# Four shared-expert tiles moved ahead of the expert units, and the final additions shared out anew

**Trace summary.** The page is one execution under the profiler, slowest core; times in us unless marked ns, Lnnn a source line. Parts: engine busy times, 40 slices in busy tenths (PEclk is TensorE's granted clock), DMA queues, the critical chain, the costliest instruction groups (busy, mean ns, idle before and its releaser), DMA issues.

```text
span 697.2 us, 16817 instructions
## 1 busy us (share of the span) xinstructions
PE 658.7 (94%) x4658; PEld 618.8 (89%) x4659; DVE 522.2 (75%) x1072; ACT 391.5 (56%) x1245; POOL 440.3 (63%) x519
## 2 busy tenths in 40 slices
PE   8988999999999999867999999999999999999994
PEld 7877898888898888857999999999999999999993
DVE  4887877889987987788998766666666666666775
ACT  4976878777787778736554443444434444444441
POOL 4835555745587777673464277767777777775295
PEclk9999999999999999988999999999999999999999
DMA  8201353255457887426621355544444444455596
GB/s 253 39 9 38 129 191 101 89 161 175 120 130 145 168 139 139 112 83 133 148 62 41 77 76 71 75 74 75 73 70 73 71 75 75 73 100 99 140 396 235
DMA packets 77044, 79.03 MB, mean 113 GB/s; under 512 B 21738, under 2 KB 70228, under 8 KB 76980
## 3 DMA queue, kind: packets, MB, share of 16 engines
q1 hardware_dynamic: 56932, 53.66, 30.0%
q0 software_dynamic: 15760, 18.96, 16.8%
q10 hardware_dynamic: 4288, 5.64, 2.4%
HBM read 47.22 MB, written 31.01 MB: 112 GB/s over the span
## 4 chain that ended last, share of the span: by engine, by line
PE 64%; DMA 10%; ACT 8%; DVE 7%; issue 5%; POOL 4%; SPq 0%; ACTq 0%; DVEq 0%; POOLq 0%
PE ps L1331 51%; DMA slots_scratch<-record,slot 7%; PE ps L1540 4%; ACT prob L816 3%; PE ps L1396 2%; PE ps L1532 2%; POOL slots_scratch L719 2%; PE ps L1377 2%; DMA xin<-in_x 1%; DVE hmax L1108 1%; PE ps L1435 1%; DMA xrow<-xn_scratch,slots 1%; PE ps L1362 1%; ACT pTh L853 1%; DMA wk_raw<-in_L_xattn_Wk 1%
## 5 line engine op out<-in xcount | busy, mean ns | idle before, releaser
L776 POOL DMA_INDIRECT acc_scratch<-yrow,slots x71 | 113.0, 1591 | 67.1 <-ACT yrow L982 55.7
L982 ACT ACTIVATE yrow<-ps,slots 128x256 f32<-128x256 f32 x71 | 33.7, 474 | 147.6 <-PE ps L1331 147.6
L1331 PE MATMUL ps<-AU,pTh 128*128 128x256 f32 x512 | 101.2, 290 | 0.0
L1254 DVE TENSOR_TENSOR uv<-ps,b 128x704 f32<-128x704 f32 x71 | 63.3, 892 | 47.1 <-PE ps L1331 47.1
L1331 PE MATMUL ps<-w13h,uxTh 128*128 x284 | 97.7, 344 | 0.0
L1331 PE MATMUL ps<-AU,xTh 128*128 128x512 f32 x256 | 95.6, 418 | 0.0
L719 POOL DMA_INDIRECT slots_scratch<-record,slot x64 | 69.1, 1080 | 38.1 <-DMA slots_scratch<-record,slot 24.9
L1331 PE MATMUL ps<-w13h,uxTl 128*128 x284 | 91.6, 323 | 0.0
L1331 PE MATMUL ps<-w13l,uxTh 128*128 x284 | 91.3, 322 | 0.0
L769 POOL DMA_INDIRECT xrow<-xn_scratch,slots x71 | 70.3, 991 | 27.3 <-issue 20.1
L1331 PEld LDWEIGHTS ps<-AU,pTh 128*128 128x128 f32 x512 | 82.3, 191 | 0.0
(11 more groups left out here) (239 smaller groups left out, 1969.4 us busy)
## 6 DMA issues: line engine op xcount, KB each, us to landing
sums<-acc_scratch SPq DMA_DIRECT2D x16, 512.0 KB, 11.4
w_raw<-in_L_ffn_w SPq DMA_DIRECT2D x16, 352.0 KB, 4.5
xin<-in_x SPq DMA_DIRECT2D x32, 128.0 KB, 2.7
xres<-in_x SPq DMA_DIRECT2D x32, 128.0 KB, 3.0
acc_scratch<-x SPq DMA_DIRECT2D x32, 128.0 KB, 2.4
xn_scratch<-xn SPq DMA_DIRECT2D x32, 128.0 KB, 2.9
xn2T_scratch<-xn2T SPq DMA_DIRECT2D x32, 128.0 KB, 4.1
xrow<-xn2T_scratch SPq DMA_DIRECT2D x32, 128.0 KB, 4.0
```

What stands on the lines that cost most here:

```text
L776: pool.indirect_dma_start(acc_dram[u % 2], bass.IndirectOffsetOnAxis(ap=slots[:, u, 0:1], axis=0), yrow[:, m % YRING, :], None, compute_op ...
L982: act.activation(yrow[:, y, :], ps[:, 6 + m % 2, 0:D], ACT.Copy, scale=slots[:, bass.ds(u, 1), 1].bitcast(F32)).then_inc(y_ok, 1)
L1254: dve.tensor_tensor(uv[:, :, :], ps[:, 1 + 2 * p:3 + 2 * p, 0:H], bias, ALU.add).then_inc(bias_ok, 1)
L1331: last = pe.matmul(out, stationary(k, a), moving(k, b), start=(k == 0 and i == 0 and not begun), stop=(k == n - 1 and i == len(PARTS) - 1) ...
```

**Starting point.**

| what | value |
|---|---|
| time, median of 3 (range) | 704.18 us (702.06 to 705.72) |
| profiled execution, own time | 698.92 us |
| its span | 697.2 us |
| busy share PE / PEld / DVE / ACT / POOL | 94 / 89 / 75 / 56 / 63 % |
| chain that ended last: PE / DMA / ACT / DVE / issue / POOL | 64 / 10 / 8 / 7 / 5 / 4 % |
| GB/s in the last two of 40 slices | 396, 235 |

**Computes.**

```python
scores = softmax(xf @ gate_w.T); _, idx = top_k(scores + gate_b, 2)
rw = zeros((T, E)).at[arange(T)[:, None], idx].add(take_along_axis(scores, idx))
h  = silu((einsum('td,edh->teh', xf, w1) + b1) * (einsum('td,edh->teh', xf, w3) + b3))
y  = einsum('te,ted->td', rw, einsum('teh,ehd->ted', h, w2) + b2)
z  = silu((xf @ sw1 + sb1) * (xf @ sw3 + sb3)) @ sw2 + sb2
out = x + y + z          # xf is layernorm(x), D=256, H=352, E=8
```

**Modification.** NA becomes 24, so 24 shared tiles stand in front of the units and 8 behind. VectorE adds the accumulators of quads 3 and 4, GpSimd those of the other six; loads and stores get orders of their own, and VectorE's additions are spread over rows. The loads of the expert biases (`b13`) are put between the loads of shared rows. The first shared tile's first product, and the high and low rows of tiles 0 and 1, move into the drain of attention. In the last steps the transposes of the hidden rows go ahead of the second product, and the last tile but one has its hidden rows in the buffers `uxTh` and `uxTl`.

```diff
@@ -52,7 +52,7 @@
     YRING = 4
     FLIGHT = 3
     QUAD = 4
-    NA = 20
+    NA = 24
     NB = NT - NA
     R0, R1 = NA, NA + NU
     RD = R1 + NB - QUAD
@@ -457,12 +457,20 @@
 
             return 1 + [k == kind and a <= j < a + n for k, a, n in w_plan].index(True)
 
-        early_quads = [NA // QUAD, NT // QUAD - 1] + list(range(NA // QUAD + 1, NT // QUAD - 1))
-        sum_order = early_quads + [q for q in range(NT // QUAD) if q not in early_quads]
+        load_order = [6, 7, 3, 4, 0, 1, 2, 5]
+        store_order = [6, 0, 3, 1, 4, 2, 5]
+        dve_quads = [3, 4]
+        sum_order = [q for q in load_order if q not in dve_quads]
 
         def summed(q):
 
             return sum_order.index(q) + 1
+
+        def hidden_of(t):
+
+            if isinstance(t, int) and t == NALL - 2:
+                return tuple(a[:, :, :].rearrange("p a d -> p (a d)")[:, 0:H3] for a in (uxTh, uxTl))
+            return hTh[:, :], hTl[:, :]
 
         def s_bank(p):
             return (1, 6)[p]
@@ -570,10 +578,6 @@
             sp.wait_ge(O_ok, NT)
             sp.wait_ge(lg_ok, NT)
             sp.wait_ge(x2_ok, NT)
-            for e in range(E):
-                for i, b in enumerate((b1, b3)):
-                    sp.dma_start(b13[:, e, i * H:(i + 1) * H],
-                                 b[e, :].rearrange("(a h) -> a h", a=1).to_broadcast([P, H])).then_inc(b13_in, 16)
             def unit_slots(u):
                 wait(sp, slots_in[u % RING], 16 * (u // RING))
                 row = sp.value_load(unit_row[0:1, u:u + 1], min_val=0, max_val=(BLOCKS - 1) * P)
@@ -581,6 +585,11 @@
 
             for t in range(RING, NA):
                 shared_x(t)
+                e = t - RING
+                if e < E:
+                    for i, b in enumerate((b1, b3)):
+                        sp.dma_start(b13[:, e, i * H:(i + 1) * H],
+                                     b[e, :].rearrange("(a h) -> a h", a=1).to_broadcast([P, H])).then_inc(b13_in, 16)
             sp.wait_ge(eid_ok, 1)
             for i in range(FLIGHT):
                 sp.wait_ge(scat_out[i], 16 * len(range(i, TOP * NT, FLIGHT)))
@@ -593,16 +602,18 @@
             sp.wait_ge(y_out[1], 16 * len(range(1, NU, 2)))
             for m in range(YRING):
                 sp.wait_ge(shared_row_out[m], 16 * len(range(m, NA, YRING)))
-            for q in sum_order:
+            for q in load_order:
                 b, j = divmod(q * QUAD, TPB)
                 for i in range(2):
                     sp.dma_start(sums[:, i, q, :, :], acc_tiles[i][:, b, j:j + QUAD, :]).then_inc(sums_in[q], 16)
-            for q in range(NT // QUAD - 1):
+            for q in store_order:
                 b, j = divmod(q * QUAD, TPB)
-                if q < NA // QUAD:
+                if q in dve_quads:
+                    sp.wait_ge(out_ok, 2 + dve_quads.index(q))
+                elif q < NA // QUAD:
                     sp.wait_ge(both_ok, summed(q))
                 else:
-                    sp.wait_ge(out_ok, q - NA // QUAD + 1)
+                    sp.wait_ge(out_ok, 1)
                 sp.dma_start(out_tiles[:, b, j:j + QUAD, :], sums[:, 0, q, :, :]).then_inc(all_out, 16)
             for i in range(QUAD):
                 sp.wait_ge(last_ok, i + 1)
@@ -930,6 +941,11 @@
                 tile_step(s, par)
                 for n in high_at.get(s, ()):
                     high13(n // KD, n % KD)
+                t = s - (NT + 3)
+                if t in (0, 1):
+                    act.wait_ge(O_ok, NT)
+                    act.wait_ge(xrow_in[t], 16)
+                    act.activation(uxTh[:, t, :], xrow[:, t, :], ACT.Copy).then_inc(uxTh_ok, 1)
                 if s == 9:
                     act.wait_ge(sw_in, 80)
                     act.activation(ws13h[:, :, :], ws13[:, :, :], ACT.Copy).then_inc(sw_hi, 1)
@@ -989,7 +1005,7 @@
                         wait(act, Y_ok, t + 1)
                         act.activation(zrow[:, t - R1, :], ps[:, 6 + m % 2, 0:D], ACT.Copy).then_inc(z_row_ok, 1)
                 t = s
-                if has(t, NALL):
+                if has(t, NALL) and not (isinstance(s, int) and s < 2):
                     p = m % 2
                     if is_routed(t, routed):
                         wait(act, X_ok, t - R0 + 1)
@@ -1002,16 +1018,19 @@
                 t = s - 3
                 if has(t, NALL):
                     wait(act, H_ok, t + 1)
-                    wait(act, Y_ok, t)
-                    act.activation(hTh[:, :], ps[:, 5, 0:H3], ACT.Copy).then_inc(hTh_ok, 1)
+                    if isinstance(t, int) and t == NALL - 2:
+                        act.wait_ge(UV_ok, NALL)
+                    else:
+                        wait(act, Y_ok, t - 1 if isinstance(t, int) and t == NALL - 1 else t)
+                    act.activation(hidden_of(t)[0], ps[:, 5, 0:H3], ACT.Copy).then_inc(hTh_ok, 1)
                 t = s - 2
                 if has(t, NALL):
                     p = m % 2
                     wait(act, z_ok, t + 1)
                     act.activation(hid[:, p, 0:H], hid[:, p, 0:H], ACT.Silu).then_inc(h_ok, 1)
-                if isinstance(s, int) and 1 <= s < 1 + E // 2:
-                    high2(2 * s - 2)
-                    high2(2 * s - 1)
+                if isinstance(s, int) and 2 <= s < 2 + E // 2:
+                    high2(2 * s - 4)
+                    high2(2 * s - 3)
                 if isinstance(s, int) and 8 <= s < 8 + E - EARLY13:
                     high13(s - 8 + EARLY13, 0)
                     high13(s - 8 + EARLY13, 1)
@@ -1206,6 +1225,10 @@
                               chosen[:, :, :], gv[:, :, 0:n], rank[:, :, :])
                 for n in low_at.get(s, ()):
                     low13(n // KD, n % KD)
+                t = s - (NT + 3)
+                if t in (0, 1):
+                    dve.wait_ge(uxTh_ok, t + 1)
+                    dve.tensor_tensor(uxTl[:, t, :], xrow[:, t, :], f32(uxTh[:, t, :]), ALU.subtract).then_inc(uxTl_ok, 1)
 
             def low13(e, k):
                 wait(dve, w13_hi, KD * e + k + 1)
@@ -1216,7 +1239,9 @@
                 flat = [a[:, e, :, :].rearrange("p c d -> p (c d)") for a in (w2l, w2_raw, w2h)]
                 dve.tensor_tensor(flat[0], flat[1], f32(flat[2]), ALU.subtract).then_inc(w_lo, 1)
 
-            unit_low_at = {15: (10,), 16: (11,), 17: (12,), 18: (13,), 19: (14, 15)}
+            z_rows = {R1 + 5: (0,), R1 + 6: (1,), R1 + 7: (2, 3)}
+            sum_rows = {R1 + 5: (0,), R1 + 6: (1,), R1 + 8: (2, 3), R1 + 9: (4, 5), R1 + 10: (6, 7)}
+            unit_low_at = {15: (10,), 16: (11,), 17: (12,), 18: (13,), 19: (14,), 20: (15,)}
             dve.wait_ge(small_in, 80)
             steps(NT, 2, 6, begin_step, begun=3)
 
@@ -1237,8 +1262,12 @@
                 t = s - 3
                 if has(t, NALL):
                     wait(dve, hTh_ok, t + 1)
-                    wait(dve, Y_ok, t)
-                    dve.tensor_tensor(hTl[:, :], ps[:, 5, 0:H3], f32(hTh[:, :]), ALU.subtract).then_inc(hTl_ok, 1)
+                    if isinstance(t, int) and t == NALL - 2:
+                        dve.wait_ge(UV_ok, NALL)
+                    else:
+                        wait(dve, Y_ok, t - 1 if isinstance(t, int) and t == NALL - 1 else t)
+                    high, low = hidden_of(t)
+                    dve.tensor_tensor(low, ps[:, 5, 0:H3], f32(high), ALU.subtract).then_inc(hTl_ok, 1)
                 t = s - 1
                 if has(t, NALL):
                     p = (m + 1) % 2
@@ -1250,6 +1279,8 @@
                     else:
                         bias = bs13[:, :].rearrange("p (a h) -> p a h", a=2)
                     wait(dve, UV_ok, t + 1)
+                    if isinstance(t, int) and t == 0:
+                        dve.wait_ge(xn2_ok, NT)
                     wait(dve, z_ok, t)
                     dve.tensor_tensor(uv[:, :, :], ps[:, 1 + 2 * p:3 + 2 * p, 0:H], bias, ALU.add).then_inc(bias_ok, 1)
                     wait(dve, bias_ok, t + 1)
@@ -1260,14 +1291,19 @@
                 if isinstance(s, int) and s in unit_low_at:
                     for n in unit_low_at[s]:
                         low13(n // KD, n % KD)
-                q = s - NALL + NT // QUAD - 2 if isinstance(s, int) else -1
-                if NA // QUAD <= q < NT // QUAD - 1:
-                    z0 = (q - NA // QUAD) * QUAD
-                    row = sums[:, 0, q, :, :].rearrange("p a d -> p (a d)")
+                for z in z_rows.get(s, ()) if isinstance(s, int) else ():
+                    q, i = divmod(NA + z, QUAD)
                     dve.wait_ge(both_ok, summed(q))
-                    dve.wait_ge(z_row_ok, z0 + QUAD)
-                    dve.tensor_tensor(row, row, zrow[:, z0:z0 + QUAD, :].rearrange("p a d -> p (a d)"),
-                                      ALU.add).then_inc(out_ok, 1)
+                    dve.wait_ge(z_row_ok, z + 1)
+                    last = dve.tensor_tensor(sums[:, 0, q, i, :], sums[:, 0, q, i, :], zrow[:, z, :], ALU.add)
```

(44 more changed lines are left out.)

**Outcome.** Change in run time: +0.99%.

The change made the kernel slower: 711.68 us median (708.27 to 714.50) against 704.88 us (702.06 to 707.43) for the kernel before in the same comparison, a ratio of 1.0099 with a 95% interval of 1.0062 to 1.0135, or 6.8 us.

The account below looks back on a forecast made before the run. The end was taken as set by the chain of last scatter-add, read-back, GpSimd's adds and stores. Tail +5.9, wait -1.1, front +0.3 gave +5.1 us, shaded to +4.5: 708.7 us, range 704.0 to 712.5.

Parts of the forecast that it names:

- The front and the start of the chain: Four more tiles run ahead of the last expert unit, so the accumulator read-back starts 4 x 3.32 = 13.3 us later.
- 0.8 us won in front: Before the units: 1.1 us of waiting for the first gathered unit goes, 0.3 us is lost to later routing.
- 24 instead of 32 row additions: In the tail, GpSimd adds 24 row blocks instead of 32, which by its 27.5 us saves 6.9 us.
- 2 us of waiting for data: In GpSimd's add chain: VectorE's two quads are loaded between GpSimd's second and third, an estimated 2 us of waiting.
- one quad and four rows: Stores left after GpSimd's last add, instead of three quads and four rows: an estimated 2.5 us less.
- neither VectorE nor the drain (TensorE's last tiles) outlasts GpSimd: In the tail, VectorE's early wait and the last three tiles' drain were both to finish no later than GpSimd.
- the 5.1 us of the sum: Whole kernel: +5.9 us tail, -1.1 us wait, +0.3 us routing; shaded to +4.5 for a smoother add chain.
- some 5 us too early: In the tail, VectorE meets its first accumulator rows only some 5 us after its place in the order; TensorE must wait.
- a better drain of the last three tiles: At TensorE's end, the better drain was to roughly pay for its wait of some 5 us for VectorE.
- The first tile's product in the drain of attention: Gains little: it runs ahead of the last tile's transposes, so routing starts later; 0.3 us of loss counted.
- The wait of 1.1 us for the first gathered unit: In front of the expert units: this wait goes, as routing is now hidden, saving 1.1 us.

**Why the prediction was right in direction and size, and which step failed.**

The forecast was 708.7 us, slower, in a range of 704.0 to 712.5; 711.68 us was measured. The main cause of the outcome is that the four tiles moved in front no longer cover the chain behind the last expert unit (scatter-add, read-back of both accumulators, additions, stores). From the last scatter-add to the end the kernel before takes 45.4 to 45.7 us; with four tiles of 3.32 us less over it, 32.2 us would have been needed to break even. The changed kernel took 42.4 and 42.9 us, a loss of 10 to 11 us. With VectorE's additions one to three steps later it took 39.1 and 40.4 us, with 24 tiles in front and nothing else changed 40.0 us, a loss of 7 to 8 us. So about 7 to 8 us come from the move and about 3 us from VectorE's additions standing so early that it waits for their data and TensorE waits for it. The times agree: beside a kernel before of 701.1 us the changed kernel was 1.56% slower, 10.9 us, and with the later additions, beside one of 699.35 us, 0.99%, 6.9 us. Their intervals (8.4 to 13.5 and 4.3 to 9.5 us) overlap, so the split rests on the traces.

Sharing out the additions could hardly have saved it. Read-back and stores move 12.6 MB (23 transfers of 512 KB and 4 of 128 KB). With the later additions the DMA moved 405 to 419 GB/s from 684 to 703 us; at 410 GB/s the 12.6 MB take 30.7 us, and the first load was issued 3.7 us after the last scatter-add. That is 34.4 us as an estimate from this trace, more than the 32.2 us.

- The front and the start of the chain: the read-back was to start 13.3 us later less 0.8 us won in front, GpSimd's 24 instead of 32 row additions were to save 6.9 us, and 2 us of waiting for data were to come on top. GpSimd was to end 7.6 us later and ended 7.9 us later. That nearness is in part luck: the read-back started 12.6 us later, but the new wait for data was 4.9 us, and the additions took 18.3 us and not 20.6. With 24 tiles in front and all 32 rows on GpSimd the additions took 24.6 us instead of 27.5, and the tail of 40.0 us lies between the 39.1 and 40.4 us with two quads on VectorE; giving the quads away won nothing that shows.
- After GpSimd's last addition one quad and four rows were to remain for the stores instead of three quads and four rows, an estimated 2.5 us less: this step failed. From GpSimd's last addition to the end it took 9.2 us, not 5.3, against 7.8 before. The prediction held that neither VectorE nor the drain (TensorE's last tiles) outlasts GpSimd. VectorE finished its second quad at 699.04 us, 1.7 us after GpSimd's end at 697.33, and the in-order store queue had that quad in front of two more; the last row of the last tile was added at 700.30 us. The 3.9 us missed here are most of the gap between the 5.1 us of the sum and the 9.3 us by which the two traces differ. With the additions later, GpSimd ended last again, and 6.2 us were left after it.
- VectorE was to meet its first accumulator rows some 5 us too early: right, 5.3 us by its own two waits and 5.3 us on TensorE. That a better drain of the last three tiles roughly pays for it was wrong: TensorE's last product ended 35.7 and 37.1 us after the last scatter-add, with 24 tiles in front and nothing else changed 28.0 us. With the new drain and VectorE's additions later it was 26.5 and 31.4 us. Not foreseen was that TensorE came back at half clock, a granted 0.50, and the next tile took 5.05 us instead of 3.33. By the Trainium skill, page "TensorE: Matmul & The Clock Gate", Part 1, the default state is the throttled one and activity releases it; the trace agrees, with full clock again from 684 us.
- Also not foreseen: two row additions of VectorE took 1.70 to 1.83 us while GpSimd was adding, and 0.75 us right after it had stopped. The Trainium skill, page "SBUF — State Buffer", section "Who interferes with whom", says that a VectorE instruction with two SBUF inputs contends with a GpSimd instruction that reads SBUF; the trace agrees. The kernel before added four rows with one instruction of 128x1024. Beside GpSimd's additions that took 1.74 to 1.77 us, about as long as two instructions of one row each after the change:

```profile
681.01 1.77 DVE L1269 TENSOR_TENSOR sums<-sums,zrow 128x1024 f32<-128x1024 f32 x1
```

- The first tile's product in the drain of attention was to gain little: right. The last tile's transposes moved from 310.50 to 313.93 us, and with that product taken out again the stretch from the drain to the first gathered unit was 88.9 us, the same as with it on that chip (90.4 to 90.8 us in three other traces with it). Overlooked was that the rest of the new front slows the routing. Its last record is scattered 74.4 to 77.2 us after the gate product of the last tile but one in the six traces with the new front or most of it, 66.5 to 72.5 us in the four with the old one, and 70.7 us in one with the bias loads spread and nothing else changed. With 24 tiles in front this is hidden; with 20 tiles TensorE waited 9.9 us.
- The wait of 1.1 us for the first gathered unit was to go: right for the two traces, but the size was taken from one execution. In two further traces of the same program it was 0.8 and 6.5 us. On a chip where the kernel before took 712.47 us, 24 tiles alone were within 0.1% of it (interval 0.24% below to 0.41% above). That the kernel before waited long there, and that the move paid for itself by hiding this wait, is argued, since it has no trace from there.

The two traces of the first comparison differ by 9.3 us, the timed medians by 6.8 us. What makes up the 2.5 us between is not shown; that the forecast came as near to the timed loss as it did is in part luck.

What stays open: why the routing records' scattering takes 66.5 us after the same point in one execution of the program and 72.3 us in another, and which part of the new front makes it longer still.

**What to carry to other kernels.**

Work moved from behind a stage to in front of it fills a wait there, but it also uncovers what ran under it; price both ends, the bytes to be moved under the shorter cover too, and take the wait from more than one execution when it hangs on a chain of small DMAs. A cheap addition given to an engine that others wait for must come after its data has landed, because the in-order engine passes its wait on (here 5.3 us to TensorE, and a tile of 5.05 us instead of 3.33 behind that). When an in-order queue does the stores, the last producer in its order sets the end, so compare all producers' last pieces and not only the busiest engine's.

**What the runs showed of the hardware that was not expected.**

The same program on the same chip took 710.28 us in one execution where its other executions there had a median of 699.35 us. Against the first trace, of 698.92 us, 6.3 us more of TensorE's wait for gathered rows and 3.0 us more before the routing account for most of it. Two 128x256 float32 additions on VectorE from SBUF took 0.75 us alone and 1.70 to 1.83 us beside GpSimd's additions, where one instruction of 128x1024 took 1.74 to 1.77 us. After a gap of 5.3 us TensorE's granted clock was 0.50 in the two microseconds from 682 us, and 0.98 in the next two.
